# An attention and a convolution layer on eight cores: shared PSUM banks and a second buffer of added probabilities

## The edit

Scores, maxima and side tiles are given out of six shared banks (0, 1, 2, 3, 6, 7), with at most 2, 3 and 2 of a kind held at once; each takes the one that the model in schedule() has free first, and waits for that bank's last reader. Between two denominators, scores and maxima may take acc_d's bank too. probsum has two buffers for the whole run; before, the second lay in y_first and was used up to step 46, and from then on there was one. Its room comes from four small constants, which move into probsum, and from attn_home: the high halves of the first image's split attention go into w_hi. DEN_GROUPS has 26 entries for 24. Z_ON_ACT has ScalarE copy 8 of the first image's 24 turned tiles for 24 before, and none of the second's for 8; VectorE copies the others. The last store is split in two by rows. The constants of the schedule are set anew; some of them are left out below.

```diff
-SUM_RING = 1
+SUM_RING = 2
...
-DEN_GROUPS = [(8,), (4, 2, 2), (4, 4), (4, 2, 2), (8,), (8,), (4, 4), (4, 4), (4, 2, 2), (3, 3, 2), (3, 5), (8,)]
+DEN_GROUPS = [(8,), (4, 2, 2), (4, 4), (4, 2, 2), (8,), (8,), (4, 4), (4, 4), (2, 2, 4), (2, 2, 2, 2), (2, 2, 4), (8,)]
...
-Z_ON_ACT = ((1, 1, 1), (0, 1, 0))
+Z_ON_ACT = ((0, 0, 1), (0, 0, 0))
...
-SECOND_SUM = 46
+DEN_LAG = 3
...
-SUM_HOMES = [w % 2 if DEN_LAST[w] < SECOND_SUM else 0 for w in range(len(DEN_FIRST))]
-DEN_AT = [last + (3 if last < SECOND_SUM else 2) for last in DEN_LAST]
+SUM_HOMES = [w % SUM_RING for w in range(len(DEN_FIRST))]
+DEN_AT = [min(last + DEN_LAG, LAST + PV_LAG - 1) for last in DEN_LAST]
...
-        return jobs + ([("store", b, ct)] if row == IMG - CHUNK_ROWS else [])
+        if (b, ct) == (BATCHES - 1, CT - 1) and row in (WINDOWS[-2][2][-1], WINDOWS[-1][2][-1]):
+            jobs.append(("store_rows", b, ct, w))
+        elif row == IMG - CHUNK_ROWS:
+            jobs.append(("store", b, ct))
+        return jobs
...
-        score_free, max_free = [0.0] * 2, [0.0] * MAX_BANKS
-        exp_end, tile_end, side_free, side_before = 0.0, {}, 0.0, 0.0
+        free, held = {bank: 0.0 for bank in SHARED_BANKS}, {}
+        exp_end, tile_end = 0.0, {}
         waiting = sorted(((at, n, job) for n, (at, job) in enumerate(entry for u in side for entry in u)))
         late = list(products)
...
+        def bank_free(kind):
+
+            ends = sorted(free[bank] for bank, tile in held.items() if tile[0] in KINDS[kind])
+            limit = BANK_LIMITS[kind]
+            return max(min(free[bank] for bank in banks_for(kind)), ends[-limit] if len(ends) >= limit else 0.0)
+
+        def banks_for(kind):
+
+            return [bank for bank in free if kind != "side" or bank != DEN_BANK]
+
+        def hold(tile):
+
+            kind = next(kind for kind, names in KINDS.items() if tile[0] in names)
+            bank = min(banks_for(kind), key=free.get)
+            placed[tile], held[bank], free[bank] = bank, tile, float("inf")
+            return bank
+
+        def release(tile, at):
+
+            if held.get(placed[tile]) == tile:
+                free[placed[tile]] = at
...
-            elif score_left and score_free[k % 2] <= at_pe + READY:
+            elif score_left and bank_free("scores") <= at_pe + READY:
...
-            elif maxima_left and behind > -MAX_SLACK and max_free[took % MAX_BANKS] <= min(at_pe, score_free[k % 2]):
+            elif maxima_left and behind > -MAX_SLACK and bank_free("maxima") <= min(at_pe, bank_free("scores")):
...
-                start = max(at_pe, score_free[k % 2])
+                start = max(at_pe, bank_free("scores"))
+                bank = hold(("scores",) + divmod(k, HG))
                 at_pe = start + 0.233 + (0.1 if start > at_pe else 0)
                 begin = max(at_act, at_pe + 0.21)
-                at_act, score_free[k % 2], exp_end = begin + 0.493, begin + 0.64, begin + 0.64
+                at_act, free[bank], exp_end = begin + 0.493, begin + 0.64, begin + 0.64
...
+                    free[hold(job)] = at_dve + 0.12
...
+                    if job[0] == "den" and DEN_FIRST[job[1]] % KT == 0:
+                        at_pe = max(at_pe, free.pop(DEN_BANK, 0.0))
+                        held.pop(DEN_BANK, None)
+                    elif job[0] == "copy_den" and job[1] < HALVES - 1:
+                        free[DEN_BANK] = max(at_act, at_pe) + 0.7
...
-QK_STEPS = {1: (1.0, 3.2), 2: (5.7, 12.5), 3: (22.8, 30.7), 4: (36.8, 42.5), 5: (55.2, 60.3)}
-X_STATS = (0.8, 6.2)
-X_NORM = (12.6, 22)
-V_SECOND = (43.1, 50.2)
-PROJ_STEPS = ((51.5, 54.5), (61.5, 65.5))
+QK_STEPS = {1: (1.0, 3.2), 2: (5.7, 12.5), 3: (22.8, 30.2), 4: (36.8, 42.5), 5: (55.2, 63.1)}
+X_STATS = (0.3, 5.2)
+X_NORM = (10.8, 22.0)
+V_SECOND = (41.6, 51.0)
+PROJ_STEPS = ((51.7, 54.7), (62.5, 65.5))
...
+SHARED_BANKS = (0, 1, 2, 3, 6, 7)
+DEN_BANK = 4
+BANK_LIMITS = {'scores': 2, 'maxima': 3, 'side': 2}
+KINDS = {"scores": ("scores",), "maxima": ("smax", "max_rows"), "side": ("qk", "v", "proj", "turn", "gn")}
+READ_OUT = {"qk_lo": "qk", "v_out": "v", "proj_out": "proj", "turn_out": "turn"}
+ORDER, PLACED = schedule()
...
-    elif i < first_step and t[0] == "smax":
+    elif i < first_step:
         banks = EARLY_BANKS
-    elif i >= last_step:
+    elif t in PLACED:
+        banks = (PLACED[t],)
+    else:
         banks = (2, 6, 7)
-    elif t[0] == "max_rows":
-        banks = (0, 1, 3)
-    elif i > last_max:
-        banks = (2, 1) if t[0] == "turn" else (2,)
-    elif t[0] in ("smax", "max_rows", "gn") or between:
-        banks = (0, 1, 3)
-    else:
-        banks = (2,)
...
-        lin_x_s = sb("lin_x_s", [P, REACH_X])
-        band_s = sb("band_s", [P, REACH_X])
-        lin_y_s = sb("lin_y_s", [P, REACH_Y])
-        band_y_s = sb("band_y_s", [P, REACH_Y])
...
-        tmp_x, tmp_y, rinv = [scratch[:, at:at + width]
-                              for at, width in ((0, REACH_X), (REACH_X, REACH_Y), (REACH_X + REACH_Y, 1))]
+        lin_x_s, band_s, tmp_x, lin_y_s, band_y_s, tmp_y, rinv = [
+            scratch[:, REACH_X * n:REACH_X * n + width] for n, width in enumerate((REACH_X,) * 3 + (REACH_Y,) * 3 + (1,))]
         ys = [y_first, v[:].rearrange("p t c -> p (t c)").rearrange("p (t n) -> p t n", t=CT)]
-        sums = [probsum[:, 0],
-                y_first[:].rearrange("p t n -> p (t n)")[:, 0:HG * QN].rearrange("p (j q) -> p j q", j=HG)]
-        attn_home = sb("attn_home", [P, GROUPS, 2, 2 * P], F32R)
...
-        attn_first = (attn_home[:],
-                      w_lo[:, :, 0:2 * C].rearrange("p t (h o) -> p t h o", h=2)[:, :, :, 0:2 * P])
+        attn_first = [w[:, :, 0:2 * C].rearrange("p t (h o) -> p t h o", h=2)[:, :, :, 0:2 * P] for w in (w_hi, w_lo)]
...
-                    sp.wait_ge(den_done, max(w for w, home in enumerate(SUM_HOMES) if home == 1) + 1)
+                    sp.wait_ge(xn_lo_ready, XN_PARTS)
...
+            def store_rows(b, ct, w):
+
+                sp.wait_ge(out_ready, window_count(b, ct, w))
+                split = WINDOWS[-1][0] * IMG
+                rows = slice(split, TOK) if w == WINDOWS_CT - 1 else slice(0, split)
+                sp.dma_start(out_b[b][:, ct, rows], ys[b][:, ct, rows]).then_inc(stored, 16)
...
-                if k >= 2:
-
-                    pe.wait_ge(exp_done, k - 1)
-                elif SCORE_BEFORE[k]:
-                    wait_read(pe, SCORE_BEFORE[k])
-                pe.matmul(score_t[k % 2][:], kp[0:3 * D + 1, s, j, t * P:(t + 1) * P],
+                ps = bank_of(pe, ("scores", u, j))
+                pe.matmul(ps[:], kp[0:3 * D + 1, s, j, t * P:(t + 1) * P],
                           qp[0:3 * D + 1, s, qc, j, :], start=True, stop=True).then_inc(st_full, 1)
...
-                if b == 0 and qc > 0:
-
-                    act.wait_ge(proj_full, CT * qc)
-                if b > 0:
-
+                if b == 0:
+
+                    act.wait_ge(qk_full, 4 * (ALL - 1))
+                    if qc > 0:
+                        act.wait_ge(proj_full, CT * qc)
+                else:
+
+                    act.wait_ge(proj_full, CT * QC)
```

More of the change, by code:

```diff
@@ L344, in woven @@
         at_pe, at_act, at_dve = 0.0, 0.0, 0.0
-        score_free, max_free = [0.0] * 2, [0.0] * MAX_BANKS
-        exp_end, tile_end, side_free, side_before = 0.0, {}, 0.0, 0.0
+        free, held = {bank: 0.0 for bank in SHARED_BANKS}, {}
+        exp_end, tile_end = 0.0, {}
         waiting = sorted(((at, n, job) for n, (at, job) in enumerate(entry for u in side for entry in u)))
         late = list(products)
-        jobs, k, n, took = [], 0, MAX_AHEAD, 0
+        jobs, k, n = [], 0, MAX_AHEAD
+        def bank_free(kind):
[12 more added lines that the diff above has]
+                free[placed[tile]] = at
         while k < LAST * HG or waiting or late:
@@ L362, in woven @@
                 at_dve = max(at_dve, at_pe, at_act if job[0] in ("qk_lo",) else 0) + DVE_COST[job[0]] if job[0] in DVE_COST else at_dve
[L363 to L366, removed]
+                if job[0] in READ_OUT:
+                    release((READ_OUT[job[0]],) + job[1:], (at_act + .15) if job[0] == "v_out" else at_dve + .12)
                 continue
-            side_ready = top and (top[2][0] == "conv" or top[2][0] in ("qk", "proj", "v") and top[2][3] > 0 or (side_before if top[2][0] == "turn" and n > HALVES * MAX_UNITS else side_free) <= at_pe + READY)
+            side_ready = top and (top[2][0] == "conv" or top[2][0] in ("qk", "proj", "v") and top[2][3] > 0 or bank_free("side") <= at_pe + READY)
             maxima_left = n < HALVES * MAX_UNITS or n == HALVES * MAX_UNITS and k >= (LAST - KT) * HG - ROWS_AHEAD
@@ L404, in woven @@
                     if job[0] == "smax":
-                        at_pe = max(at_pe, max_free[took % MAX_BANKS]) + 0.233
+                        at_pe = max(at_pe, bank_free("maxima")) + 0.233
                         at_dve = max(at_dve, at_pe + 0.21) + 0.6
```

(96 more changed lines are left out.)

## What the kernel has to compute

```python
# x: 16 images, 384 channels, 32 x 32, float32
# _gn(v), 32 groups: (g - mean) / sqrt(var + eps)
# layer 0: attention over the 1024 tokens, 12 heads of 32; xt: the tokens of _gn(x)
qkv = jnp.einsum('bnc,oc->bno', xt, qkv_w)
...
attn = jnp.einsum('bhnd,bhmd->bhnm', q, k) * SCALE
attn = jax.nn.softmax(attn, axis=-1)
out = jnp.einsum('bhnm,bhmd->bhnd', attn, v)
...
out = jnp.einsum('bnc,oc->bno', out, proj_w) + proj_b
...
# x = x + out, as 384 x 32 x 32 again
# layer 1: depthwise 11 x 11 convolution of _gn(x); kernels are weights @ relu(1 - d / radius), 4 points a channel
out = lax.conv_general_dilated(x, kernels[:, None, :, :], window_strides=(1, 1), padding=[(pad, pad), (pad, pad)], dimension_numbers=('NCHW', 'OIHW', 'NCHW'), feature_group_count=PLANES)
# x = x + out
```

## Baseline

| | |
|---|---|
| time, median of 3 runs | 548.63 us (548.11 to 551.04) |
| the profiled execution's own time | 551.45 us |
| its span, slowest core | 549.6 us (cores 544.8 to 549.6) |
| PE busy | 526.7 us (96%) |
| DVE, ACT, POOL busy | 359.4, 326.5, 402.4 us (65, 59, 73%) |
| chain that ended last | PE 81%, DVE 8%, ACT 4%, DMA 3% |

### One profiled run, no edit

The page is one execution under the profiler, slowest core; times in us unless marked ns, Lnnn a source line. Parts: engine busy times, 40 slices in busy tenths (PEclk is TensorE's granted clock), DMA queues, the critical chain, the costliest instruction groups (busy, mean ns, idle before and its releaser), DMA issues.

```text
span 549.6 us, 8442 instructions; the slowest of 8 cores (544.8 to 549.6 us)
## 1 busy us (share of the span) xinstructions
PE 526.7 (96%) x2862; PEld 344.9 (63%) x2862; DVE 359.4 (65%) x609; ACT 326.5 (59%) x627; POOL 402.4 (73%) x312
## 2 busy tenths in 40 slices
PE   5989799999999999999999999999999999998997
PEld 5878555644455545667666656444447667687996
DVE  4579787667767766666577677776665546574543
ACT  2721365678756665656745655677687888606550
POOL 5510199988999879999789988988898535416660
PEclk9799899999999999999999999999999999999999
DMA  8272273004700144004262002530000010211100
GB/s 229 71 172 58 79 178 91 2 22 96 174 21 2 39 113 120 2 1 136 45 153 56 1 21 58 118 79 2 20 2 21 1 39 21 103 50 39 40 38 39
DMA packets 20882, 35.08 MB, mean 64 GB/s; under 512 B 7208, under 2 KB 9576, under 8 KB 20840
## 3 DMA queue, kind: packets, MB, share of 16 engines
q1 hardware_dynamic: 20696, 34.15, 24.0%
q10 hardware_dynamic: 144, 0.39, 0.4%
HBM read 12.23 MB, written 3.24 MB: 28 GB/s over the span
## 4 chain that ended last, share of the span: by engine, by line
PE 81%; DVE 8%; ACT 4%; DMA 3%; issue 2%; SPq 1%; POOL 1%; ACTq 0%; DVEq 0%; POOLq 0%
PE score_t L1013 16%; PE acc_o L1028 16%; PE side L988 15%; PE side L976 8%; PE side L1090 7%; DVE halfmax L1508 6%; PE acc_d L1042 4%; PE side L1125 3%; PE side L959 2%; ACT probs L1255 2%; PE side L1070 2%; PE acc_d L1090 2%; PE score_t L1125 1%; PE score_t L1070 1%; DMA y_first<-in_x 1%
## 5 line engine op out<-in xcount | busy, mean ns | idle before, releaser
L1508 DVE TENSOR_REDUCE halfmax<-side 128x1 f32<-128x512 f32 x370 | 236.1, 682 | 107.1 <-PE side L988 106.8
L1255 ACT ACTIVATE probs<-score_t 128x512 f32<-128x512 f32 x384 | 216.5, 598 | 108.4 <-PE score_t L1013 99.7
L1013 PE MATMUL score_t<-qp,kp 97*128 97x512 f32 x384 | 160.9, 426 | 6.6 <-ACT probs L1255 2.7
L988 PE MATMUL side<-kp,qp 96*128 96x512 f32 x370 | 147.5, 421 | 2.9 <-DVE halfmax L1508 1.0
L782 POOL TENSOR_TENSOR probsum<-probsum,probs 128x1024 f32<-128x1024 f32 x58 | 136.6, 2387 | 0.0
L782 POOL TENSOR_TENSOR probsum<-probs 128x1024 f32<-128x1024 f32 x34 | 80.4, 2386 | 57.2 <-ACT probs L1255 45.1
L1013 PEld LDWEIGHTS score_t<-qp,kp 97*128 97x128 f32 x384 | 72.5, 190 | 49.9 <-ACT probs L1255 28.3
L988 PEld LDWEIGHTS side<-kp,qp 96*128 96x128 f32 x370 | 69.7, 189 | 50.0 <-issue 18.5
L1028 PE MATMUL acc_o<-probs,v 128*32 128x512 f32 x768 | 92.3, 598 | 0.0
L1090 PE MATMUL side<-tent,stage 128*128 128x182 f32 (+5 forms) x288 | 54.5, 332 | 0.0
L1090 PEld LDWEIGHTS side<-tent,stage 128*128 128x128 f32 x288 | 48.2, 190 | 4.3 <-issue 1.7
(11 more groups left out here) (160 smaller groups left out, 639.8 us busy)
## 6 DMA issues: line engine op xcount, KB each, us to landing
qp<-stage SPq DMA_DIRECT2D x72, 128.0 KB, 2.4
kp<-zw SPq DMA_DIRECT2D x69, 128.0 KB, 2.4
rden<-den_rows SPq DMA_DIRECT2D x11, 256.0 KB
attn<-in_x SPq DMA_DIRECT2D x4, 512.0 KB, 4.9
y_first<-in_x SPq DMA_DIRECT2D x6, 256.0 KB, 6.4
y_first<-in_x SPq DMA_DIRECT2D x3, 512.0 KB, 7.1
out_y<-y_first SPq DMA_DIRECT2D x3, 512.0 KB, 2.6
v<-in_x SPq DMA_DIRECT2D x3, 512.0 KB, 6.2
```

Of the source, the lines that this page charges most:

```text
L988: pe.matmul(ps[:], qp[0:3 * D, s, t // MT, j, t % MT * P:(t % MT + 1) * P], kp[0:3 * D, s, j, keys * QN:(keys + 1) * QN], start=True, stop ...
L1013: pe.matmul(score_t[k % 2][:], kp[0:3 * D + 1, s, j, t * P:(t + 1) * P], qp[0:3 * D + 1, s, qc, j, :], start=True, stop=True).then_inc(st_ ...
L1255: act.activation(probs[:, u % PROB_RING, j, :], score_t[k % 2][:], ACT.Exp, scale=SCALE).then_inc(exp_done, 1)
L1508: dve.tensor_reduce(halfmax[:, half, col, keys:keys + 1], side[BANK["smax", a, k]][:], AX.X, ALU.max).then_inc(smax_read, 1)
```

## Forecast, written ahead of the run

The prediction took TensorE to bound the attention. From 548.6 us it took off 6 (banks), 0.5 (second buffer) and 0.3 (store) and added 2.1 (denominators): 543.9 us, with a range of 537 to 550 us.

## Measured

Run time went down by 3.0%.

The kernel after the change takes 533.39 us (median of 4 runs) against 549.84 us before in the same session: a ratio of 0.9695, with a 95% interval of 0.9648 to 0.9741.

The account below looks back on a forecast made before the run.

Parts of the forecast that it names:

- the term of the second buffer: In the attention's probability sums, additions start before the old sum is read; GpSimd, waiting 57 us, is nearly the limit: 0.5 us gained.
- TensorE bounds the attention: From 60 to 430 us TensorE is the limit, with only 5.8 and 1.2 us idle before scores and maxima.
- Hidden waits for banks: In TensorE's attention matmuls, some 10 us of bank waits hide in busy rows; half, plus 1 us shown, gives 6 us.
- A side tile no longer waits for bank 2: With six shared banks, qk, v, proj and turn tiles need not await bank 2's readout; part of the 6 us bank gain.
- Two more denominators cost 2.1 us: In the attention, 26 denominator groups for 24 cost TensorE about 1.06 us each, 2.1 us back.
- Copies moved from ScalarE to VectorE: Moving most turned-tile copies relieves ScalarE near the attention's end, where TensorE rarely stops: nothing to 1 us gained.
- The smaller last store: At the kernel's end, the last 512 KB store takes 2.6 us to land; a smaller last piece saves 0.3 us.
- The ramp stays: The part before 60 us, ahead of the attention, stays about as it is.
- On the other side: A score takes a bank VectorE still reads; TensorE stalls for a late maximum: 554 us. Chance of slower: 0.15.

## Afterwards

### Why the prediction had the way right and the size wrong

The main cause of the 16.5 us, with some 8 us of them, is that a score no longer needs one of two banks of its own. With two banks in turn it waited until the exponential two before had read its bank. With the banks shared and all else old, the kernel took 542.5 us, 0.9854 of before (0.9813 to 0.9896); with the very same order of work and shared banks for everything but scores it took 550.2 us, 0.9985 (0.9962 to 1.0008). The second buffer of added probabilities is the second cause, but only on top of this. With the banks shared alone TensorE stood still 3.6 us for sums that GpSimd had not finished (2.5 us of it at step 70); it had stood 0 us for them before, and stands 0 us after the whole change. The second buffer undone in the kernel after, with the old denominators, leaves 0.9840 for 0.9695; done alone, with fixed banks, it makes the kernel slower, 1.0068.

The prediction took 6 us for the banks, 0.5 us for the second buffer and 2.1 us back for two more denominators. Added one after another, in this order, the shared banks gave 8.0 us, the second buffer with the new denominator groups and the moved copies 5.1 us where the prediction had a loss of 1.6 us, and the new constants of the schedule 3.6 us where it had no term. The largest miss is thus the term of the second buffer.

Point by point:

- *TensorE bounds the attention.* Right: the gains came with fewer waits of TensorE for others, and its work stayed the same but for two denominators.
- *Hidden waits for banks are some 10 us, of which half is gained, and 1 us of the shown ones.* The right kind of wait, but sized too small. By the starts of the matmuls 17.9 us were hidden before and 5.4 us shown; sharing the banks alone left 10.5 and 2.1 us, so it took 7 us of hidden and 3 us of shown waits for the 5 and 1 forecast. It gained 1.5%, 8 us for the 6 forecast, and some 10 us on cores at full clock. The waits of the weight loads pointed to it in the trace before: 27.7 us of scores on exponentials in 71 waits and 17.8 us of maxima on VectorE in 42, of which 20 us together are left after. The Trainium skill, in Perfetto Trace Analysis, section Identifying the Most-Contended Engine, says that the matmul's busy share is no good measure of the headroom, because matmuls are pipelined; the trace agrees, with 96% busy before and 97% after a gain of 3%.
- *A side tile no longer waits for bank 2.* The wrong tile. In the kernel before, qk and v tiles waited only 0.7 and 1.3 us for their banks' readers by the weight loads, and sharing among maxima and side tiles alone gave 0.15% with an interval that holds zero.
- *Two more denominators cost 2.1 us.* Not seen: without them the kernel took 0.9723 of before, and with them 0.9695, with intervals that overlap. By their rows they do cost TensorE about 1 us each; that the shorter groups give it back is not shown by itself.
- *The second buffer gains 0.5 us, as GpSimd waits 57 us in all and so is not the limit.* This is the step that failed most. On core 2, 31.7 us of this is one wait up to the first addition of the run and 12.3 us are the waits for old sums themselves; some 12 us in 390 is all that GpSimd then waited for exponentials, and from 200 to 250 us it was busy for 50.0 of 50 us. The prediction also left out that a TensorE made faster by the banks comes to wait for the sums. With one buffer in the kernel after, near step 70, a wait of 5.30 us of GpSimd for the old sum went on to hold TensorE up for 2.69 us. Undone together with the groups and lags, the buffer was worth 1.45%, some 8 us for the 0.5 us put down; with the old groups in both it was 1.2%. More than half of it comes without the clock: on the one core at full clock the attention took 401.5 us with one buffer, and 396.5 to 397.9 us with two on all eight. The rest goes with the clock: on the seven other cores stretches at 0.50 of the granted clock follow the stop, and the attention took up to 405.0 us, at a mean clock of 0.987. The Trainium skill, in TensorE: Matmul & The Clock Gate, section HAM oscillation, describes waits for a DMA between groups of matmuls after which TensorE works on at half clock; here the wait is for GpSimd, and the trace shows the same, with 0.53 and 0.50 behind the stop.
- *Copies moved from ScalarE to VectorE gain 0 to 1 us.* Not tried alone. ScalarE's busy time fell from 326.5 to 310.4 us, VectorE's rose from 359.4 to 374.4 us.
- *The smaller last store saves 0.3 us.* From VectorE's last addition to the end of the core's span it took 3.1 to 3.2 us on the eight cores before and 2.4 us on all eight after: 0.7 us saved. The 2.6 us of the forecast was read from the first image's stores (out_y<-y_first); the last one (out_y<-v) took 2.6 to 2.8 us too, and its smaller piece 1.9 to 2.0 us.
- *The ramp stays.* Right: 57.1 and 56.7 us to the first exponential on cores at full clock.
- *On the other side: scores stall for late maxima, 554 us.* Such waits exist after the change (2.5 and 1.4 us of scores on VectorE) but are far smaller than the 27.7 us on exponentials that they replace.
- *No term for the new constants of the schedule.* With the old ones in the kernel after it took 0.9761 of before for 0.9695, 3.6 us, with intervals that overlap; at full clock the attention took 398.4 to 400.4 us with them, for 396.5 to 397.9 us.

The parts do not add up. With shared banks, the second buffer under the old constants goes from 0.9854 to 0.9761 (with the new groups and the moved copies) and the new constants then to 0.9695; with one buffer, new constants and moved copies go from 0.9854 to 0.9840, which is no difference. The constants therefore pay only where both other parts are in. They do not do so by the clock, as the times at full clock show; by which waits stays open.

### What to carry to other kernels

When an engine runs an in-order stream and looks 96% busy, read what its weight loads waited for, by line and releaser, and not only the idle time of its matmuls. Then size it by how far apart the matmuls start, as the weight loads' waits fell by 25 us here for 13 us of time. Two tiles in turn tie a producer to every hiccup of its consumer; the same number of banks, shared with neighbours that wait for another engine, takes the hiccups up. Split an engine's idle time by what it waited for and when before calling it slack: of 57 us here, over half was the start of the run. A change that takes a wait off a second engine can be worth nothing, or less, until the first limit is gone, so try such parts together as well as alone.

### What the runs showed of the hardware

- A stop of TensorE of 2.69 us for one sum was followed by stretches of 5 us with a granted clock of 0.53 and 0.50, 0.50 being the lower level of 1.2 GHz. On another core of the same run the same stop of 2.69 us was followed by no such stretch. A denominator that takes 1.06 us at full clock took 1.94 us there.
- The mean clock of a core moved its span as much as a part of the change did: within one run of the kernel with one buffer, 535.1 us at 0.994 and 541.3 us at 0.981.
- Of one wait for an exponential the weight load showed 1.54 us and the matmul 1.23 us; one of 0.51 us on the weight load showed 0.19 us on the matmul, and those of about 0.19 us nothing: these matmuls started 0.23 to 0.24 us after the one before, as without a wait.
- Behind a product with v or a denominator the next score or maximum started 0.52 us after that product's last matmul, all 45 times before and all 39 after (cores 0 and 2, 60 to 450 us), and each weight load there showed a wait of 0.84 us.
